# AV of two head pairs in one half step, with q and v trading PSUM banks

## The edit

In the half steps 22, 26, ... 62 AV of two pairs is done, in the half steps between none; pair 28 stays at 64. The second of two pairs writes `tr_ps`, the first `av_ps`. q goes back to `b6_ps` for all pairs, and v, from unit 9 on, to `tr_ps`. The second AV waits until v's result has left that bank, and v waits until the second AV's has. VectorE copies both results in the same place of its list where it copied one.

```diff
@@
   + tuple(f"zf_in{i}" for i in range(4)) + tuple(f"zf_st{i}" for i in range(4)) + tuple(f"out{i}" for i in range(4))
 
 U_DMA = 12
-Q_TR = 8
+Q_LATE = 8
+V_TR = 9
 WO_HS = [23 + 2 * w for w in range(16)] + [55, 57, 59, 61, 63, 64, 65, 66]
 WO_BY_HS = {i: w for w, i in enumerate(WO_HS)}
 WO_IN_B6 = (20, 22)
...
         if g < NP:
-            (B6_USERS if g < Q_TR else TR_USERS).append(("q", g))
+            B6_USERS.append(("q", g))
             B7_USERS.append(("k", g))
...
         if 0 < g < NP - 1:
-            B6_USERS.append(("v", g + 1))
+            (B6_USERS if g + 1 < V_TR else TR_USERS).append(("v", g + 1))
     if i in WO_BY_HS:
...
 B7_AT = {b: n + 1 for n, b in enumerate(B7_USERS)}
+
+
+def av_pairs_at(i):
+
+    if U_DMA + 10 <= i < 64:
+        return ((i - 10) // 2, (i - 8) // 2) if i % 4 == 2 else ()
+    return (28,) if i == 64 else ()
+
+
+def in_tr(g):
+    return 7 <= g < 28 and g % 2 == 1
 
...
     def q_done(e, g, what):
-        if g < Q_TR:
-            e.wait_ge(sem["b6_" + what], B6_AT[("q", g)])
+        e.wait_ge(sem["b6_" + what], B6_AT[("q", g)])
+
+    def v_done(e, m, what):
+        if m < V_TR:
+            e.wait_ge(sem["b6_" + what], B6_AT[("v", m)])
         else:
-            e.wait_ge(sem["tr_" + what], TR_AT[("q", g)])
+            e.wait_ge(sem["tr_" + what], TR_AT[("v", m)])
 
...
             s, p = divmod(g, 8)
-            q_ps = b6_ps[:, :] if g < Q_TR else y_ps[0]
-            if g < Q_TR:
-                b6_bank(("q", g))
-            else:
-                tr_bank(("q", g))
+            b6_bank(("q", g))
             if s == 0:
...
                     xt_ready(s, cc // 2)
-                i = mm(q_ps, wqkvT[:, p * 1024 + cc * 128:p * 1024 + cc * 128 + 128], xT_at(s, cc, 0, 512), cc == 0, cc == 7)
-            i.then_inc(sem["b6_mm" if g < Q_TR else "tr_mm"], 1)
+                i = mm(b6_ps[:, :], wqkvT[:, p * 1024 + cc * 128:p * 1024 + cc * 128 + 128], xT_at(s, cc, 0, 512), cc == 0, cc == 7)
+            i.then_inc(sem["b6_mm"], 1)
 
...
             hv, tt = divmod(r, 4)
-            b6_bank(("v", m))
+            if m < V_TR:
+                b6_bank(("v", m))
+            else:
+                tr_bank(("v", m))
+                if av_pairs_at(2 * m - 2):
+                    e.wait_ge(sem["av_out"], av_pairs_at(2 * m - 2)[-1] + 1)
             if m < 4:
...
                         wqkvT[:, 20480 + cc * 512:20480 + cc * 512 + 512]
-                    i = mm(b6_ps[:, :], xT_at(s, cc, tt * 128, 128), wv, cc == 0, cc == 7)
-            i.then_inc(sem["b6_mm"], 1)
+                    i = mm(b6_ps[:, :] if m < V_TR else y_ps[0], xT_at(s, cc, tt * 128, 128), wv, cc == 0, cc == 7)
+            i.then_inc(sem["b6_mm" if m < V_TR else "tr_mm"], 1)
 
...
                     e.wait_ge(sem[f"pt{b}"], v)
-            if g:
+            if in_tr(g):
+                v_done(e, g + 4, "out")
+            elif g:
                 e.wait_ge(sem["av_out"], g)
-            e.wait_ge(sem["b6_out"], B6_AT[("v", 4 * n + 3 if n else 3 * (g // 2))])
+            v_done(e, 4 * n + 3 if n else 3 * (g // 2), "out")
             for c in range(2):
...
                         o = (n % 2) * 2048 + (2 * c + kb) * 512 + (g % 4) * 128 + hh * 64
-                        i = mm(ap(av_ps, 512, 64, 64 * hh, c * 256, (1, 256)), vtok[:, o:o + 64],
+                        i = mm(y_ps[0 if in_tr(g) else 1][64 * hh:64 * hh + 64, c * 256:c * 256 + 256], vtok[:, o:o + 64],
                                ap(pts, 8192, 128, 0, (2 * g + c) % 8 * 1024 + hh * 512 + kb * 128, (256, 2), (1, 128)),
...
                 score_pair(u // 2)
-            if not odd and i >= U_DMA + 8 and i < 66:
-                av_pair((i - 8) // 2)
+            for p in av_pairs_at(i):
+                av_pair(p)
             if i == 14:
...
                 exp_part(e, u, 3).then_inc(sem["ex"], 1)
-            if not odd and 0 < g < Q_TR:
+            if not odd and 0 < g < Q_LATE:
                 q_out(e, g)
...
                 exp_part(e, u, 3).then_inc(sem["ex"], 1)
-            if not odd and Q_TR <= g < NP:
+            if not odd and Q_LATE <= g < NP:
                 q_out(e, g)
...
             e.wait_ge(sem["sc_mm"], 2 * (g - 4) + 2)
-        e.mul(qT[:, (g % 4) * 512:(g % 4) * 512 + 512], b6_ps[:, :] if g < Q_TR else y_ps[0], 0.125).then_inc(
-            sem["b6_out" if g < Q_TR else "tr_out"], 1)
+        e.mul(qT[:, (g % 4) * 512:(g % 4) * 512 + 512], b6_ps[:, :], 0.125).then_inc(sem["b6_out"], 1)
 
...
         else:
-            e.wait_ge(sem["b6_mm"], B6_AT[("v", m)])
+            v_done(e, m, "mm")
         if n >= 2 and tt == 0:
...
             o = (n % 2) * 2048 + tt * 512
-            e.copy(vtok[:, o:o + 512], b6_ps[:, :]).then_inc(sem["b6_out"], 1)
+            e.copy(vtok[:, o:o + 512], b6_ps[:, :] if m < V_TR else y_ps[0]).then_inc(
+                sem["b6_out" if m < V_TR else "tr_out"], 1)
 
...
         o = (s % 2) * 4096 + p * 512
-        (e.copy if 2 * g < U_DMA else e.tensor_copy)(aoT[:, o:o + 512], av_ps[:, :]).then_inc(sem["av_out"], 1)
+        (e.copy if 2 * g < U_DMA else e.tensor_copy)(aoT[:, o:o + 512], y_ps[0 if in_tr(g) else 1]).then_inc(sem["av_out"], 1)
 
...
                 pt_out(e, u - 2)
-            if not odd and i >= U_DMA + 8 and i < 66:
-                av_out(e, (i - 8) // 2)
+            for p in av_pairs_at(i):
+                av_out(e, p)
             if i == 65:
```

## What the kernel has to compute

```python
qkv = x @ Wqkv.T
q, k, v = heads(...)                      # per head, then in chunks of 256 tokens
scores = jnp.einsum('bhnqd,bhnkd->bhnqk', qc, kc) * scale * lam
attn = jax.nn.softmax(scores, axis=-1)
out = jnp.einsum('bhnqk,bhnkd->bhnqd', attn, vc)   # "AV" below
x = _layernorm(x + out @ Wout.T + bout)
h = jax.nn.gelu(x @ W1[E - 1] + b1[E - 1])
y = (h @ W2[E - 1] + b2[E - 1]) * softmax(x @ Wr.T)[:, E - 1:E]
x = _layernorm(x + y)
```

## The kernel as it stood

| | us |
|---|---|
| time, median of 3 | 738.69 (738.68 to 740.15) |
| the profiled execution's own time | 740.98 |
| its span, slowest core (the others 734.5 to 736.5) | 739.4 |
| TensorE busy | 726.5 (98%) |
| VectorE / ScalarE / GpSimd busy | 333.6 / 303.0 / 214.0 |
| granted clock of TensorE, by core | 0.997 to 0.999 |

### One profiled run, no edit

One profiled execution on the slowest core, in us unless ns is written; L12 is line 12 of the kernel. 1 busy time (PEld: TensorE's weight loads), 2 busy tenths in 40 slices (PEclk: granted clock), 3 DMA queues, 4 the chain that ended last, 5 costly groups with the idle time before them and its releaser, 6 DMA issues.

```text
span 739.4 us, 12342 instructions; the slowest of 8 cores (734.5 to 739.4 us)
## 1 busy us (share of the span) xinstructions
PE 726.5 (98%) x3835; PEld 335.6 (45%) x3835; DVE 333.6 (45%) x701; ACT 303.0 (41%) x793; POOL 214.0 (29%) x396
## 2 busy tenths in 40 slices
PE   8999989999999999999999999999999999999996
PEld 3655434444444444444444444444444444444443
DVE  1576656777777681540001433332000000787775
ACT  5677756567767664224335121221344332000001
POOL 9254756676565866003022000002100000000000
PEclk9999999999999999999999999999999999999999
DMA  8999996799789999429859444435940000343542
GB/s 143 171 164 190 182 148 117 136 190 189 145 149 172 178 204 189 122 72 181 175 87 142 142 142 172 145 140 149 181 69 0 1 1 1 114 159 129 168 158 100
DMA packets 103840, 100.12 MB, mean 135 GB/s; under 512 B 75488, under 2 KB 75744, under 8 KB 103776
## 3 DMA queue, kind: packets, MB, share of 16 engines
q1 hardware_dynamic: 88656, 69.70, 37.9%
q0 software_dynamic: 14832, 28.84, 25.9%
q10 hardware_dynamic: 288, 0.79, 0.5%
HBM read 85.15 MB, written 25.17 MB: 149 GB/s over the span
## 4 chain that ended last, share of the span: by engine, by line
PE 92%; DMA 3%; ACT 1%; issue 1%; DVE 1%; POOL 1%; DVEq 0%; ACTq 0%; POOLq 0%; SPq 0%
PE b_ps L456 37%; PE sc_ps L456 32%; PE tr_ps L456 13%; PE av_ps L456 10%; DMA wqkvT<-wv 2%; DMA pts<-pex 1%; PE tr_ps L622 1%; ACT pex L898 1%; POOL pex L397 0%; DVE bns L1044 0%; DVE nm L1002 0%; POOL xT L332 0%; DVE nm L1006 0%; ACT xring L877 0%; POOL wqkvT L336 0%
## 5 line engine op out<-in xcount | busy, mean ns | idle before, releaser
L456 PE MATMUL sc_ps<-x1T,w1h 128*128 128x512 bf16 x1024 | 223.3, 379 | 0.0
L456 PEld LDWEIGHTS sc_ps<-x1T,w1h 128*128 128x128 bf16 x1024 | 99.9, 98 | 120.8 <-issue 1.1
L397 POOL TENSOR_SCALAR pex<-pex,rr 128x256 bf16<-128x256 bf16 x256 | 117.3, 475 | 98.4 <-DVE rr L975 98.1
L898 ACT ACTIVATE pex<-sc_ps,nm 128x256 bf16<-128x256 f32 x256 | 118.2, 483 | 66.0 <-DVE nm L1006 60.8
L456 PE MATMUL b_ps<-xT,wqkvT 128*128 128x512 bf16 x320 | 76.2, 381 | 0.3 <-ACT vtok L920 0.2
L893 ACT ACTIVATE hT<-sc_ps,cst_sb 128x512 bf16<-128x512 f32 x64 | 43.6, 687 | 74.1 <-PE sc_ps L456 74.1
L456 PE MATMUL b_ps<-woT,aoT 128*128 128x512 bf16 x256 | 60.3, 379 | 0.0
L456 PE MATMUL b_ps<-wqkvT,xT 128*128 128x512 bf16 (+2 forms) x288 | 58.9, 349 | 0.5 <-DMA wqkvT<-wv 0.5
L456 PE MATMUL b_ps<-w2h,hT 128*128 128x512 bf16 x256 | 56.6, 379 | 0.0
L898 ACT ACTIVATION_READ_ACCUMULATOR pex<-sc_ps,nm 128x1 f32 x256 | 55.1, 215 | 0.0
L1113 DVE SCALAR_TENSOR_TENSOR xres<-tr_ps,p,xres 128x512 f32<-128x512 f32 x4 | 3.0, 746 | 113.2 <-PE tr_ps L456 113.2
(11 more groups left out here) (134 smaller groups left out, 823.0 us busy)
## 6 DMA issues: line engine op xcount, KB each, us to landing
z1d<-xring SPq DMA_DIRECT2D x18, 512.0 KB, 3.3
w1h<-w POOLq DMA_DIRECT2D x32, 256.0 KB, 5.5
w2h<-w POOLq DMA_DIRECT2D x32, 256.0 KB, 17.9
xres<-z1d SPq DMA_DIRECT2D x16, 512.0 KB, 4.0
xring<-z1d SPq DMA_DIRECT2D x16, 512.0 KB, 4.0
z1d<-xres SPq DMA_DIRECT2D x14, 512.0 KB, 2.9
xring<-x SPq DMA_DIRECT2D x10, 512.0 KB, 5.8
wqkvT<-wqk POOLq DMA_DIRECT2D x16, 256.0 KB, 29.1
```

The costliest lines, as they stand in the source:

```text
L397: k = e.tensor_scalar(q, q, rr[:, (u % 2) * 4 + j:(u % 2) * 4 + j + 1], 1.0, ALU.mult, ALU.mult)
L456: return e.matmul(out, lhsT, rhs, start=start, stop=stop, skip_group_check=True)
L898: return e.activation(pex[:, (u % 4) * 1024 + j * 256:(u % 4) * 1024 + j * 256 + 256], sc_ps[:, (u % 2) * 1024 + j * 256:(u % 2) * 1024 + ...
```

## Timing with the edit

Slower: a run takes 0.61% more time than it did.

The changed kernel takes 743.79 us (median of 5, 743.11 to 745.54) against 738.69 us (median of 5): ratio 1.0061, 95% interval 1.0043 to 1.0079. It is slower by about 0.6%, 5.1 us.

A forecast was written before the change was run, and what follows sets the result against it. The prediction took TensorE to bound the kernel: 738.7 us plus 4.5 us for nine double steps with v waiting, less 0.2 us for the first and last, gave 743.0 us, 8 times in 10 within 740.8 to 744.8.

The forecast's parts named there:

- TensorE's queue is the limit: Where the change acts, scores, AV, q, k and v follow without a gap, so whatever leaves or delays TensorE's queue shows.
- two AVs in a row save one change of shape: On TensorE, eleven merges each take away one change of 0.12 us: 1.3 us, if nothing waits.
- v's start would move from 4.57 to 5.63 us after the scores: v waits for VectorE's second AV copy; period 1.06 us longer, net 0.50 us per pair, 4.5 us over nine double steps.
- the first double step (half step 22) has no late maxima and saves 0.1 us: At half step 22, no late row maxima delay the copies, so the double step saves 0.1 us.
- the last double step (half step 62) pays nothing and saves 0.1 us: At half step 62, no v follows behind the two AVs, so the double step saves 0.1 us.
- v's own copy leaves room before the second AV wants the bank: In v's new bank, v's own copy ends at 193.14, over 1 us before the second AV wants the bank.
- the other side: VectorE's copies come early enough for v, by maxima moved forward or early release; only 1.3 us comes off, giving 737.4 us.

## Afterwards

### Why the prediction was right

The main cause is a wait of TensorE. v was given the PSUM bank that the second of two successive AVs has just filled, VectorE copies that AV behind its row maxima and behind the first AV's copy, and in nine double steps (half steps with two AVs, each AV being the product of P and v for one pair of heads) v starts 5.62 to 5.80 us after the scores, where it would start at 5.00 us without the wait, in an engine that had no other gap there. The nine pairs of periods (a period is two half steps, and one of each two has the AVs) took 5.27 us longer on a core compared in both traces, 151.31 instead of 146.04 us. With v waiting for the first copy instead of the second, by trading the two AVs' banks, they took 145.96 us, and the median span of a core went from 741.2 to 736.2 us (735.7 before the change). With ScalarE making the second copy v did not wait at all, the nine pairs took 144.96 us, and the kernel took 737.13 us beside 738.25 us for the kernel before.

Point by point:

- That TensorE's queue is the limit, so that a wait shows in full: right. TensorE was busy 98% of the span in both kernels, and the added periods account for the 6.1 us between the spans of one core.
- That two AVs in a row save one change of shape (of the part of the array that a matmul uses) of 0.12 us: right. Two AVs took 1.00 us instead of 1.12 us, and with the wait removed a pair of periods took 16.11 us instead of 16.23 us. The Trainium skill, TensorEngine Tiling (Array Packing), section Key Properties, states that changing the tiling mode drains TensorE. The trace agrees as far as such a change costs time, 0.12 us for the one that is saved here; the draining itself is not seen in it.
- That v's start would move from 4.57 to 5.63 us after the scores, because the second AV's copy ends at 5.55 us: right in kind, a little short in size. The copy ended at 5.55 us in eight of the nine cases and at 5.48 us in the first. The term that was too small is the time from the end of the copy to v's start: the prediction put 0.08 us, for which it had no row, and it was 0.15 us in seven cases and 0.25 us in two. So a pair of periods grew by 0.57 us in six cases, 0.67 us in two and 0.50 us in the first, 5.27 us over the nine, where 4.5 us had been summed. v's start without the wait was put at 4.97 us; it was 5.00 us, and by the prediction's own numbers (4.57 + 0.56 - 0.12) 5.01 us. The sum does not use it.
- That the first double step (half step 22) has no late maxima and saves 0.1 us: right, its pair of periods took 0.10 us less.
- That the last double step (half step 62) pays nothing and saves 0.1 us, since no v follows it: wrong. There the output tile of half step 63 shares q's new bank and waited 0.70 us for ScalarE's copy of q. The period took 9.41 us instead of 8.11 us; 0.44 us of the 1.30 us is the second AV, and 0.86 us the wait. The prediction had looked for new neighbours of v in its bank, and not for those of q. With the banks exchanged and AV left as it was, this wait was the only new cost of a period, 1.3 us by the trace, and the kernel took 739.64 us beside 738.25 us.
- That v's own copy leaves room before the second AV wants the bank: right for the changed kernel. None of the nine waits was of that kind. With the two AVs' banks traded, where the first AV wants the bank, it waited 0.38 us for v's copy once, in half step 22.
- That the other side would need copies early enough for v, and would give 737.4 us: the condition was not met in the changed kernel. Where ScalarE made the copy early the time was 737.13 us, but that the two are so close is in part luck: by the trace most of the saved changes of shape (1.2 us in all, 1.08 us of it in the nine pairs) was eaten by the wait for q's copy (0.86 us), and 0.4 us of gain is all that the attention shows.

The forecast added 4.3 us to the kernel before, and the trace adds 5.9 us in the same places: 0.8 us more in the nine pairs, and 0.8 us more at the last double step (1.30 us longer there less the 0.56 us of the AV that left half step 20, so 0.74 us, where 0.1 us less had been assumed). That the time of 743.79 us is only 0.8 us above the forecast 743.0 us, and not 1.6 us, is luck. The median span of a core moved by 5.5 us in the profiled executions and by 5.9 us over all of them, while the medians of the times, set each time by the slowest of eight cores, moved by 5.1 us; beside the 738.25 us of the 24 later executions of the kernel before they moved by 5.5 us.

### What to carry to other kernels

When a matmul unit changes its PSUM bank, list for every bank who used it last and which engine empties it, at which place of that engine's list. Do it for every unit that moves: here it was done for v and not for q, and the wait on q's copy made one period 1.3 us longer with AV left as it was. The distance of the copy from the start of the period decided here, not its length: both copies took 0.68 us, and the one 0.60 us earlier in VectorE's list took most of the loss away. A merge on the saturated engine paid only where the copies that it bunches together fitted into the time until the next unit wanted either bank: here 0.12 us was to be won and up to 0.67 us was lost, and giving one copy to an engine that was idle turned the loss into the gain. The Trainium skill, Perfetto Trace Analysis, section Optimizing Tensor Performance, advises rotating independent matmul groups through different PSUM banks so that emptying one overlaps the next group's matmuls. The trace agrees, and shows that the order in which the emptying engine gets to the banks counted too: with the two banks traded v started at 5.04 to 5.20 us instead of 5.62 to 5.80 us.

### What the runs showed of the hardware

From the end of a VectorE copy to the start of the matmul that waited for it 0.15 us passed in seven of nine cases of the changed kernel (214.85 to 215.00) and 0.25 us in two (197.95 to 198.20), and the same with the banks traded (0.25 us from 194.93 to 195.18). The two are the same half steps in both kernels, 30 and 46. There v is the first unit of a new block of 512 tokens, and TensorE's list has further waits, on the transposed tiles of x, ahead of and among its matmuls; whether these make the 0.10 us was not tested. After ScalarE's copy of q it was 0.15 us (265.42 to 265.57).

The idle time that the profile writes before a waiting matmul understates what the wait cost. In one double step it writes 0.63 us before v, although v came 0.80 us later than the 5.00 us at which it started when it had nothing to wait for. The row of q and k ahead of v lasts 3.63 us, but a v that waits for nothing starts 3.46 us after the start of that row (191.17 to 194.63, with ScalarE's copy): the row runs 0.17 us past the point at which v could have started. So the waits of 4.9 us in nine cost 6.35 us: the nine pairs took 151.31 us with them and 144.96 us without.
